# MLP stage: four items in flight in 48 unrolled slots, with the remainder of g on GpSimd

## What was changed

Four items (u = 0 to 3) are in flight instead of two. The 48 turns become slots n: slot n is block (n mod 12) / 4 of item 4 (n / 12) + n mod 4, so four turns lie between two blocks of one item. All slots are unrolled in the program; there is no loop. Each engine has one `step(n)` that works on slots at fixed offsets from n. The PSUM banks stay eight: two for each item, and transposes go to the same two banks as the linears (`turn` is gone). SBUF tiles are shared: h and g of an item use the same rounded tile and remainder tile (ahi, alo), normed is written over xin, and the residual and the output stay in hin, of which an item has two in turn; the copies x1 and outb and ScalarE's save_x are gone. The remainder of g moves from VectorE to GpSimd; that of h stays on VectorE. TensorE's transposes of the normalised rows wait for all four blocks instead of one at a time. Loads are issued for four items at the start and then for each item when its xin has been transposed.

```diff
@@ -139,10 +141,16 @@
 def moments(nc, dve, tiles, stats, mom, var, s_stats, s_mom, s_var, n, sign=1, ready=lambda b: None, factor=1.0, eps=EPS):
 
 
-    at = {name: mom[:, i, :] for i, name in enumerate(MOMENTS)}
     for b in range(NB):
         ready(b)
         nc.vector.bn_stats(stats[:, b, :], tiles[b]).then_inc(s_stats, 1)
+    combine(nc, dve, stats, mom, var, s_stats, s_mom, s_var, n, sign, factor, eps)
+
+
+def combine(nc, dve, stats, mom, var, s_stats, s_mom, s_var, n, sign=1, factor=1.0, eps=EPS):
+
+
+    at = {name: mom[:, i, :] for i, name in enumerate(MOMENTS)}
     dve.wait_ge(s_stats, NB * n + NB)
     nc.vector.tensor_tensor(at["gap"], stats[:, :, 1], stats[:, :, 4], ALU.subtract).then_inc(s_mom, 1)
...
-        hin, xin = ([sb(f"{name}{s}", [P, NB, DM]) for s in range(2)] for name in ("hin", "xin"))
-        h_in = [nc.alloc_semaphore(name=f"M_h_in{s}") for s in range(2)]
-
-        def load(sp, i, s):
-            for to, of in ((hin, h), (xin, x)):
-                sp.dma_start(to[s][:, :, :], item_tokens(of, i, s)).then_inc(h_in[s], 16)
+        hin = [[sb(f"hin{u}_{p}", [P, NB, DM]) for p in range(2)] for u in range(UNITS)]
+        xin = [sb(f"xin{u}", [P, NB, DM]) for u in range(UNITS)]
+        h_in = [nc.alloc_semaphore(name=f"M_h_in{u}") for u in range(UNITS)]
+
+        def load(sp, t):
+            round_, u = divmod(t, UNITS)
+            for to, of in ((hin[u][round_ % 2], h), (xin[u], x)):
+                sp.dma_start(to[:, :, :], item_tokens(of, t // GROUPS, t % GROUPS)).then_inc(h_in[u], 16)
 
...
-        x1, normed = (sb(n, [P, NB, DM]) for n in ("x1", "normed"))
-        nrm, outb = sb("nrm", [P, NB, DM]), sb("outb", [P, NB, DM])
-        hT, g = sb("hT", [P, KD, W]), sb("g", [P, KD, W])
-        hhi, hlo = sb("hhi", [P, KD, W], F32R), sb("hlo", [P, KD, W], F32R)
-        ghi, glo = sb("ghi", [P, KD, W], F32R), sb("glo", [P, KD, W], F32R)
+        normed = xin
+        nrm, hT, g = sb("nrm", [P, NB, DM]), sb("hT", [P, KD, W]), sb("g", [P, KD, W])
+        ahi, alo = sb("ahi", [P, KD, W], F32R), sb("alo", [P, KD, W], F32R)
         stats, var, rstd, shift = (sb(n, [P, NB, c]) for n, c in (("stats", 6), ("var", 1), ("rstd", 1), ("shift", 1)))
         stats0, var0, rstd0 = (sb(n, [P, NB, c]) for n, c in (("stats0_", 6), ("var0_", 1), ("rstd0_", 1)))
         mom, mom0 = sb("mom", [P, 6, NB]), sb("mom0_", [P, 6, NB])
-        lin = [[ctx.enter_context(nc.psum_tensor(f"M_lin{s}{i}", [P, 512], F32)) for i in range(2)] for s in range(2)]
-        turn = [[ctx.enter_context(nc.psum_tensor(f"M_turn{s}{i}", [P, 512], F32)) for i in range(2)] for s in range(2)]
+        lin = [[ctx.enter_context(nc.psum_tensor(f"M_lin{u}{i}", [P, 512], F32)) for i in range(2)] for u in range(UNITS)]
 
 
...
-            def step(i):
-                for m in range(BLOCKS):
-                    first_linear(i, 0, m)
-                    if m > 0:
-                        second_linear(i, 1, m - 1)
-                    else:
-                        if precedes_pair(i):
-                            second_linear(i - 1, 1, BLOCKS - 1)
-                        turn_in(i, 1)
-                        if precedes_pair(i):
-                            turn_out(i - 1, 1)
-                    turn_normed(i, 0, m)
-                    first_linear(i, 1, m)
-                    second_linear(i, 0, m)
-                    if m == BLOCKS - 1:
-                        if follows_pair(i):
-                            turn_in(i + 1, 0)
-                        turn_out(i, 0)
-                    turn_normed(i, 1, m)
-
...
+        LAST = BLOCKS - 1
+
+        def block_of(n):
+            return n % (UNITS * BLOCKS) // UNITS
+
+        def item_of(n):
+            return n // (UNITS * BLOCKS) * UNITS + n % UNITS
+
+        def held(n, u):
+            return hin[u][n // (UNITS * BLOCKS) % 2]
+
+        def runs(n, m=None):
+            return 0 <= n < SLOTS and m in (None, block_of(n))
 
         block = ctx.enter_context(nc.Block())
 
         @block.sync
         def _(sp):
+            def load_item(n):
+                if not runs(n, 0):
+                    return
+                t, u = item_of(n), n % UNITS
+                sp.wait_ge(in_turned, 2 * (t - UNITS + 1))
+                wait(sp, stored[u], 16 * (t // UNITS - 1))
+                load(sp, t)
+
+            def store(n):
+                if not runs(n, LAST):
+                    return
+                t, u = item_of(n), n % UNITS
+                sp.wait_ge(out_added, 2 * t + 2)
+                sp.dma_start(item_tokens(out, t // GROUPS, t % GROUPS), held(n, u)[:, :, :]).then_inc(stored[u], 16)
+
+            def step(n):
+                if n >= UNITS:
+                    load_item(n + 8)
+                store(n - 4)
+
+            for n in range(0, SLOTS + 6):
+                step(n)
+            for u in range(UNITS):
+                sp.wait_ge(stored[u], 16 * ITEMS // UNITS)
 
...
+            def turn_in(n):
+                if not runs(n, 0):
+                    return
+                t, u = item_of(n), n % UNITS
+                pe.wait_ge(n0_done, t + 1)
+                wait(pe, out_added, 2 * (t - UNITS + 1))
                 for kd in range(KD):
                     for b in range(NB):
+                        last = nc.tensor.transpose(lin[u][kd][:, b * P:(b + 1) * P], normed[u][:, b, kd * P:(kd + 1) * P], ident[:, :])
                     last.then_inc(in_turned, 1)
 
+            def first_linear(n, half):
+                if not runs(n):
+                    return
+                u, m = n % UNITS, block_of(n)
+                if half == 0:
+                    pe.wait_ge(h_lo, 2 * n + 2)
+                for b in (2 * half, 2 * half + 1):
+                    to = lin[u][half][:, (b % 2) * DM:(b % 2 + 1) * DM]
                     nc.tensor.matmul(to, rowsel[:, :], bias3[:, m, :], start=True, stop=False, skip_group_check=True)
+                    passes = [(kd, a, ww) for kd in range(KD) for a, ww in ((ahi, whi), (ahi, wlo), (alo, whi))]
                     for j, (kd, a, ww) in enumerate(passes):
+                        last = nc.tensor.matmul(to, a[u][:, kd, b * P:(b + 1) * P], ww[:, 2 * m, kd, :],
                                                 start=False, stop=j == len(passes) - 1, skip_group_check=True)
+                last.then_inc(first_done, 1)
+
+            def turn_normed(n):
+                if not runs(n):
+                    return
+                u = n % UNITS
+                pe.wait_ge(b_normed, NB * n + NB)
+                for kd in range(KD):
+                    for b in range(NB):
+                        last = nc.tensor.transpose(lin[u][kd][:, b * P:(b + 1) * P], nrm[u][:, b, kd * P:(kd + 1) * P], ident[:, :])
+                    last.then_inc(b_turned, 1)
+
+            def second_linear(n, o):
+                if not runs(n):
+                    return
+                u, m = n % UNITS, block_of(n)
+                if o == 0:
+                    pe.wait_ge(g_lo, 2 * n + 2)
+                passes = [(kd, ww, a) for kd in range(KD) for ww, a in ((whi, ahi), (wlo, ahi), (whi, alo))]
+                for j, (kd, ww, a) in enumerate(passes):
+                    last = nc.tensor.matmul(lin[u][o][:, :], ww[:, 2 * m + 1, kd, o * P:(o + 1) * P], a[u][:, kd, :],
+                                            start=j == 0, stop=j == len(passes) - 1)
+                last.then_inc(second_done, 1)
+
+            def turn_out(n, half):
+                if not runs(n, LAST):
+                    return
+                u = n % UNITS
+                if half == 0:
+                    pe.wait_ge(h_added, 2 * n + 2)
+                for b in (2 * half, 2 * half + 1):
                     for kd in range(KD):
+                        last = nc.tensor.transpose(lin[u][half][:, (b % 2) * DM + kd * P:(b % 2) * DM + (kd + 1) * P],
+                                                   hT[u][:, kd, b * P:(b + 1) * P], ident[:, :])
+                last.then_inc(out_turned, 1)
+
+            def step(n):
+                second_linear(n - 3, 1)
+                first_linear(n, 0)
+                turn_out(n - 3, 0)
+                turn_out(n - 3, 1)
+                first_linear(n, 1)
+                turn_in(n + 1)
+                turn_normed(n - 1)
+                second_linear(n - 2, 0)
+
+            for n in range(-8, SLOTS + 8):
+                step(n)
 
...
+            def copy_in(n, kd):
+                if not runs(n, 0):
+                    return
+                t, u = item_of(n), n % UNITS
+                if kd == 0:
+                    wait(act, out_turned, 2 * (t - UNITS + 1))
+                act.wait_ge(in_turned, 2 * t + kd + 1)
+                nc.scalar.activation(hT[u][:, kd, :], lin[u][kd][:, :], ACT.Copy).then_inc(in_copied, 1)
+
+            def normalise(n, b):
+                if not runs(n):
+                    return
+                u = n % UNITS
+                if b == 0:
```

(250 more changed lines are left out.)

115 lines of the change are left out of this document (6 added, 109 removed).

## The computation

```python
def reference(x, ...):                        # x: [8, 1024, 256] f32
    x = x + mamba_layers(layernorm(x))        # two Mamba2 layers
    return x + ffn(layernorm(x))

def ffn(x, qweights, scales, biases, lora_a, lora_b, ln_gamma, ln_beta):
    h = x
    for blk in range(3):
        i0, i1 = 2 * blk, 2 * blk + 1
        y = qlora_linear(h, i0)               # x @ dequant(q).T + bias + (x @ la.T) @ lb.T
        y = layernorm(y, ln_gamma[blk], ln_beta[blk])
        y = gelu(y)
        y = qlora_linear(y, i1)
        h = y + h
    return h
```

## Baseline

| | us |
|---|---|
| median of 3 runs | 2084.46 |
| lowest, highest | 2078.38, 2094.24 |
| the profiled execution, its own time | 2084.11 |
| its span in the profile | 2081.9 |

### One profiled run, no edit

How to read it: one execution, slowest core, us unless ns; L and a number is a source line. 1 busy time by engine, 2 the same in 40 slices (tenths; PEclk the granted TensorE clock), 3 DMA queues, 4 the chain that set the end, 5 groups by cost and what they waited for, 6 DMA issues and landing times. The chain is left out here.

```text
span 2081.9 us, 37447 instructions
## 1 busy us (share of the span) xinstructions
PE 1865.5 (90%) x12544; PEld 1385.4 (67%) x12544; DVE 1577.4 (76%) x3503; ACT 1260.9 (61%) x2237; POOL 943.5 (45%) x840
## 2 busy tenths in 40 slices
PE   5899999999999999999999999999856888888887
PEld 4566666666676677776766677766645676666665
DVE  4777888787788867877778777787547878888885
ACT  3666667666666757776677677677403444444443
POOL 2566566666656555554555565455501111111110
PEclk9999999999999999999999999999967999999999
DMA  3011111111111111111121111110031111011100
GB/s 134 21 37 36 37 53 47 40 35 35 35 35 52 49 36 37 41 37 37 35 64 36 40 35 35 35 51 30 16 101 41 61 58 33 30 60 60 60 21 20
DMA packets 87250, 91.68 MB, mean 44 GB/s; under 512 B 4928, under 2 KB 82448, under 8 KB 87184
## 3 DMA queue, kind: packets, MB, share of 16 engines
q1 hardware_dynamic: 79360, 79.46, 11.8%
q10 hardware_dynamic: 7824, 11.37, 2.2%
HBM read 57.26 MB, written 25.17 MB: 40 GB/s over the span
## 5 line engine op out<-in xcount | busy, mean ns | idle before, releaser
L852 POOL TENSOR_TENSOR L_xc<-L_xpad,L_vec 128x512 f32<-128x512 f32 x160 | 166.1, 1038 | 320.2 <-ACT L_xpad L650 320.2
L1595 POOL TENSOR_TENSOR M_rstd<-M_var,M_power 128x4 f32<-128x4 f32 x64 | 71.3, 1115 | 461.4 <-DVE M_var L156 461.4
L374 PE MATMUL L_front<-L_uhi,L_whi 128*128 128x512 f32 x576 | 250.5, 435 | 10.3 <-DVE L_xc L1065 7.0
L1077 DVE TENSOR_TENSOR L_m<-L_dbank,L_gm 128x512 f32<-128x512 f32 x256 | 172.9, 686 | 101.5 <-ACT L_dbank L690 101.5
L1553 ACT ACTIVATE M_nrm<-M_lin,M_shift,M_rstd 128x256 f32<-128x256 f32 x192 | 92.7, 563 | 242.5 <-POOL M_shift L1603 242.5
L844 POOL TENSOR_TENSOR L_yg<-L_yg,L_sz 128x512 f32<-128x512 f32 x128 | 165.3, 1291 | 162.0 <-DVE L_yg L1092 160.8
L522 PE MATMUL L_mix<-L_wo,L_yg 128*128 128x256 f32 x1024 | 235.0, 383 | 2.6 <-POOL L_yg L844 2.6
L374 PE MATMUL L_front<-L_uhi,L_wlo 128*128 128x512 f32 x576 | 229.8, 399 | 0.0
L374 PE MATMUL L_front<-L_ulo,L_whi 128*128 128x512 f32 x576 | 229.7, 399 | 0.0
L522 PEld LDWEIGHTS L_mix<-L_wo,L_yg 128*128 128x128 f32 x1024 | 191.8, 192 | 27.5 <-POOL L_yg L844 2.8
L650 ACT ACTIVATE L_xpad<-L_front,L_pbias 128x512 f32<-128x512 f32 x160 | 110.1, 689 | 154.2 <-PE L_front L374 154.2
(11 more groups left out here) (176 smaller groups left out, 4797.6 us busy)
## 6 DMA issues: line engine op xcount, KB each, us to landing
h<-L_hres SPq DMA_DIRECT2D x32, 512.0 KB, 3.0
L_hin<-in_x SPq DMA_DIRECT2D x16, 512.0 KB, 4.6
L_hres<-in_x SPq DMA_DIRECT2D x16, 512.0 KB, 3.8
L_cc<-L_xc ACTq DMA_DIRECT2D x64, 128.0 KB, 2.3
L_hin<-h SPq DMA_DIRECT2D x16, 512.0 KB, 4.6
L_hres<-h SPq DMA_DIRECT2D x16, 512.0 KB, 3.8
M_hin<-h SPq DMA_DIRECT2D x16, 512.0 KB, 3.8
M_xin<-in_x SPq DMA_DIRECT2D x16, 512.0 KB, 4.6
```

The source lines that it names most:

```text
L374: last = nc.tensor.matmul(to[:, :], ww[:, kd, tile * P:(tile + 1) * P], a[:, kd, :], start=i == 0, stop=i == len(passes) - 1)
L852: nc.gpsimd.tensor_tensor(xc[p][:, q, :].rearrange("p (b i) -> p b i", b=NB), xpad[:, q, :, 0:P], vector(layer, "conv_w", q * TAPS, 1).uns ...
L1077: nc.vector.tensor_tensor(m[:, b, 4 * half:4 * half + 4, :], dbank[half][:, :].rearrange("p (h i) -> p h i", i=P), gm[:, b, :].unsqueeze(1 ...
```

## A guess before measuring

TensorE was taken to bound the MLP stage, with a turn falling from 10.2 to 8.4 us: 2084 less 84 us for 46 turns, plus 4 us for filling, gives about 2004 us, range 1985 to 2040 us.

## On the chip

The kernel now needs 2.8% less time.

| | us |
|---|---|
| before, median of 4 runs | 2085.36 |
| after, median of 4 runs | 2026.24 (2024.81 to 2027.98) |
| ratio after to before | 0.9715, 95% interval 0.9677 to 0.9753 |
| span of the profiled execution after | 2023.0 |

The kernel is 59 us faster. From the trace after, first the line of the bias product (192 of them, first and last start), then the busy time of each engine in two stretches of 100 us. The columns are those of the earlier trace rows.

The account below looks back on a forecast made before the run.

Parts of the forecast that it names:

- contention: MLP stage: GpSimd's two remainders contend with VectorE, helping lengthen the chain from statistics to normalised rows; turn 10.5 us.
- the other side: MLP stage: GpSimd's remainders lengthen the chain past its slack; turn 10.5 us, time 2102 us; within 1% 0.05, slower 0.03.
- TensorE should set the pace: MLP stage: a turn needs 7.9 us of TensorE, against about 6.9 us left on VectorE.
- Each turn takes 8.4 us, which saves 84 us: MLP stage: turn falls from 10.2 to 8.4 us; 46 turns times 1.8 us is 84 us.
- an average of 6.9 us for each turn: MLP stage: VectorE's need falls from 8.2 to about 6.9 us a turn without g's remainder, 1.29 us.
- The 0.5 us that the forecast allowed over TensorE's 7.9: MLP stage: some waits stay as VectorE runs in fixed order at over 80%, so a turn takes 8.4 us.
- GpSimd has room for the remainders at 1.3 us each: MLP stage: GpSimd, busy 15 us of 100, can take g's two remainder instructions even at 1.3 us each.
- The clock should stay high: TensorE in the MLP stage: four items give waits most of a turn as slack, avoiding half clock (1.52 against 0.84 us).
- Filling costs 4 us more: Start of the MLP stage: four items are loaded and added before the first product, costing about 4 us more.

## Looking back

### Why the prediction was right on the direction and wrong on the size of a turn

The forecast was 2004 us, within 1985 to 2040, against 2084 before; the kernel took 2026.2 us, 59 us less than before where 80 were forecast. The main cause of the gain is four items in flight, with the order and the shared tiles that come with them. With the change made but for the move to GpSimd (the remainder of g stays on VectorE, in a place of its order where it is ready), the kernel took 2011.3 us, 74 us less than before. Of these, unrolling the old loop alone gave 13 us (2072.5 us). The move of the remainder of g to GpSimd gave nothing: alone on the old kernel it cost 19 us (2104.7 us), and as part of the change it costs 15 us (2026.2 against 2011.3 us). So, if the parts add up: 13 for unrolling, 61 for four items with their tiles and order, 15 given back, 59 in all. How the 61 us part between the four items and the smaller things that come with them (no copy of x on ScalarE, shared tiles) was not tried, so depth alone is argued, from the waits of TensorE that went, and the bundle is shown.

The forecast fell short in the turn: 8.4 us were put down and 9.0 came. The step that failed is the cost of GpSimd's remainders to VectorE: contention was named as a way to the other side, and the sum put it at nothing. A kernel in which GpSimd makes only 8 of 512 columns of them, all else in place, has a turn of 8.2 us and took 1981.9 us, 44 us less. The sum was also off in its start, the other way, and that part of its closeness is luck (point 5).

Point by point:

1. *"TensorE should set the pace", a turn needs 7.9 us of it on the average and 7.2 us without the transposes in and out.* Right in eight slots of twelve. They take 7.0 to 7.7 us, against 9.0 to 9.3 before; 56 us from 1716 us on read

```profile
1716.00:1772.00 56.00, 55.83 (x372) 48.03 (x371) 47.07 (x140) 34.85 (x62) 30.43 (x29) 1.00 0.13 46
```

   TensorE busy for 55.83 of 56 us at a granted clock of 1.00, the 2.4 GHz level. The waits for the normalised rows (71.3 us of weight load idle before) have shrunk to 3.0 us.

2. *Each turn takes 8.4 us, which saves 84 us.* This is the term that was mis-sized. Counted as the forecast did, from the last bias product of the second slot to that of the last, the mean turn is 9.0 us, (2001.0 - 1584.9) / 46, against 10.2 before; the turns saved 54 us. With the remainders cut to 8 columns it is 8.2 us, (1959.1 - 1584.0) / 46, under the forecast. The last bias products of the second slot, and the line of the cut kernel:

```profile
1584.91 0.44 PE L1486 MATMUL M_lin<-M_bias,M_rowsel 96*128 96x256 bf16 x1
...
1584.01 0.44 PE L1486 MATMUL M_lin<-M_bias,M_rowsel 96*128 96x256 bf16 x1
L1486 PE MATMUL M_lin<-M_bias,M_rowsel x192: 274/285/437, 1571.5 to 1959.1; 96*128 96x256 bf16 x192
```

   The forecast also took VectorE's load as an average of 6.9 us for each turn, and so under TensorE's 7.9. It was read from the lightest stretch: VectorE is busy for 80.2 of 100 us there, and for 83.6 to 85.6 in three others of the stage before. And the load is not even. A plain slot is four statistics (1.4 us), two casts (0.75), two remainders of h (1.3), seven moments (0.7) and two additions to hT (1.4): about 5.6 us. A slot between rounds adds three to four statistics of the next item, seven more moments, four row scalings, and two output additions; VectorE is busy for 10.7 to 12.9 us of its 13.6 to 13.8. The 0.5 us that the forecast allowed over TensorE's 7.9 would have covered this unevenness alone, as the cut kernel shows, in which such slots take 10.3 to 11.7 us. It did not cover the unevenness together with point 3, which acts in these very slots. Seen from start to start: 47 distances at the plain length are 432 us before (9.2 each) and 338 after (7.2), 94 us less; what the others take above that grew from 52 to 87 us, 35 us given back; 94 - 35 = 59.

3. *GpSimd has room for the remainders at 1.3 us each.* The duration was right (1.30 us) and so was the room, yet the step missed what they do to VectorE. A row scaling of 0.41 us that starts beside a remainder takes 1.35 to 1.37 us, that is, it ends about when GpSimd's 1.28 us do. This holds for 26 of the 64, the first two in 13 groups of four; the other 38 take 0.40 to 0.42 us. Six of the 16 additions of x (1.21 us) start beside a remainder and take 1.90 to 2.22 us. The program makes them meet: GpSimd makes the root that the row scaling waits for and goes on to two remainders at once, so the first two scalings of a group run beside them. Cutting the remainders to 8 columns, with all else in place, returned all 64 scalings to 404 to 415 ns and took 44 us off the kernel. Not every instruction is held up: 115 statistics that start beside a remainder keep their 0.41 to 0.44 us. The Trainium skill, on the page "SBUF — State Buffer", section "SBUF: two separate sides", says that VectorE and GpSimd have one pair of ports in common, which VectorE needs in a two-port mode or with two inputs in SBUF, and that whichever starts first holds it for a whole instruction while the other fully blocks. The trace agrees: it is not all four scalings that are a little slower, but two that are each later by about the rest of GpSimd's instruction (1.37 and 1.35 us, then 0.40 and 0.40). And where an addition of x started 0.7 us ahead of a remainder, it was the remainder that took 1.63 us instead of 1.28.

4. *The clock should stay high.* It does in plain slots and not in the long ones. In 39 us with three long slots

```profile
1675.00:1714.00 39.00, 29.93 (x182) 27.37 (x181) 33.01 (x95) 16.90 (x30) 14.82 (x14) 0.87 0.20 65
```

   the granted clock is 0.87: after its 3.0 us of waiting TensorE ran sixteen transposes in about 3.3 us instead of 1.7, at the lower level of 1.2 GHz (granted clock 0.53 from 1807.66 to 1811.20 us). The same followed each of the twelve waits of 3.0 to 3.2 us. Where the wait was 1.4 us, in the cut kernel, the transposes took 1.07 and 1.04 us with the granted clock at 1.00. That is how a delay of 1.9 us on VectorE came to 3.2 us for a slot: the late transposes hold up ScalarE's copy and the second linear, for which VectorE then waits 0.37 and 0.63 us in the slot from 1800 us; both of these waits are gone when the remainders are cut.

5. *Filling costs 4 us more.* It did not: the first product starts at 1572.4 us, before at 1573.5, and the last bias product of the second slot is at 1584.9 us, before at 1590.3. So 5 us were saved where 4 were put down as lost. In all, 54 + 5 = 59 us, where the forecast had 84 - 4 = 80: the two errors went opposite ways, and had the start cost the 4 us, the forecast would have been off by some 31 us instead of 22.

6. *The other side: GpSimd's work lengthens the chain from the statistics to the normalised rows.* This chain held (3.0 us of waits in the stage). The contention named beside it was real but acted elsewhere, on the preparation of the next items.

Not settled: how the rest of a long slot divides. In the cut kernel, where it takes 10.3 to 11.7 us, TensorE is busy for 8.9 to 9.1 us of it, since it makes sixteen transposes more than in a plain slot, and waits 1.3 to 1.4 us for VectorE's output addition; VectorE is busy for 8.8 to 10.8 us and waits 0.8 to 1.1 us for GpSimd's root of the preparation. With 1.3 us more for VectorE (the remainder of g on it, in its good place) these slots take 10.8 to 12.9 us, 0.5 to 1.2 us more each, while plain ones stay at 7.1 to 7.5. That VectorE's bunched work sets them is argued from these numbers. Moving the preparation three slots ahead left the time as it was (2025.7 us): the first product came 10 us later, the turns took 9 us less, the slots that got the preparation became the long ones (11.0 to 14.9 us), and the scalings still met the remainders (0.88 us on the average). A finer spread, of one item's preparation over several slots, was not tried.

### What to carry to other kernels

Sum an engine's work for each kind of step in a software pipeline, not for the average step: the pace is the sum of the maxima, and an engine with room on the average can still set some of the steps, as VectorE seems to do here in four slots of twelve. Depth in flight pays where engines wait for each other in a chain, as here 2.0 us of each plain turn, while moving work off an engine that was not the pace gave nothing. Before elementwise work moves from VectorE to GpSimd, look at which VectorE instructions will run beside it, and keep the two from being released by the same event.

### What the runs showed that was not expected

- The place of two instructions in VectorE's order decided 260 us: with the same work on the same engines the kernel took 2271.4 us with the remainder of g just ahead of the addition to hT, and 2011.3 us with it between two statistics. In the first, TensorE and VectorE wait for each other by turns (3.7 and 3.0 us in a slot of 13.6).
- 30.4 us of idle weight load that the trace before gives as issue, at the loop's turns, were worth only 13 us once the loop was unrolled.
- GpSimd's reciprocal root of four columns takes 1.38 us for the roots of a block (from 1600 to 1960 us) and 1.01 us for those of the preparation, in the same kernel. Why is open; they are the same with the remainders cut to 8 columns.
